# Statistics and scales of the 22 late chunks of node features: taken in the first part of the filter stage

**Profiler page.** One profiled execution on the slowest core, in us unless ns is written; L12 is line 12 of the kernel. 1 busy time (PEld: TensorE's weight loads), 2 busy tenths in 40 slices (PEclk: granted clock), 3 DMA queues, 4 the chain that ended last, 5 costly groups with the idle time before them and its releaser, 6 DMA issues. The chain is left out here.

```text
span 7154.4 us, 145414 instructions
## 1 busy us (share of the span) xinstructions
PE 4363.1 (61%) x28573; PEld 3510.4 (49%) x28573; DVE 3852.7 (54%) x11981; ACT 2920.5 (41%) x7788; POOL 5380.8 (75%) x5313
## 2 busy tenths in 40 slices
PE   2888888878888887645555555555444444444444
PEld 1666666667777763444444444444333333333333
DVE  8888888868888877645555555555211111111111
ACT  2666666654444446523333333333222222222222
POOL 6777777778888885577777777777677777777777
PEclk9999999999999998756666666666555555555555
DMA  4666666579988878633333333333211111111112
GB/s 110 189 179 181 180 178 162 149 169 189 189 189 189 187 157 270 208 87 105 105 105 105 105 104 105 104 105 103 66 55 56 56 56 56 56 56 56 56 56 54
DMA packets 688198, 873.33 MB, mean 122 GB/s; under 512 B 132159, under 2 KB 512839, under 8 KB 687791
## 3 DMA queue, kind: packets, MB, share of 16 engines
q1 hardware_dynamic: 446068, 530.23, 26.4%
q0 software_dynamic: 239488, 340.85, 20.5%
q10 hardware_dynamic: 2544, 1.21, 0.1%
HBM read 615.80 MB, written 255.96 MB: 122 GB/s over the span
## 5 line engine op out<-in xcount | busy, mean ns | idle before, releaser
L1904 POOL DMA_INDIRECT got<-table_dram,cidx x3328 | 3154.1, 948 | 1056.9 <-issue 1001.4
L1952 PE MATMUL bank<-got,share 128*128 128x128 f32 x6656 | 1618.9, 420 | 1827.6 <-DMA got<-table_dram,cidx 1731.8
L1952 PEld LDWEIGHTS bank<-got,share 128*128 128x128 f32 x6656 | 1398.1, 311 | 1971.6 <-issue 1782.4
L2006 ACT ACTIVATE share<-cto_node,etcol 128x128 f32<-128x128 bf16 x3328 | 1081.8, 395 | 2772.9 <-PE bank L1952 2114.5
L1534 POOL DMA_INDIRECT msg_dram<-total,idx x1008 | 985.7, 978 | 335.5 <-issue 316.3
L1548 POOL DMA_INDIRECT acc_dram<-total,idx x656 | 1035.0, 1578 | 209.2 <-issue 173.1
L307 DVE SCALAR_TENSOR_TENSOR xs<-bank,mask_hi,xs 128x128 f32 x416 | 145.8, 351 | 1681.6 <-PE bank L1952 1681.6
L1127 PEld LDWEIGHTS bank<-w,soft 128*128 128x128 f32 x3328 | 441.3, 193 | 63.6 <-issue 48.7
L1127 PE MATMUL bank<-w,soft 128*128 128x128 f32 x3328 | 442.0, 276 | 0.0
L1118 PE MATMUL bank<-edges_t,w 128*128 128x512 f32 x832 | 429.6, 598 | 2.4 <-DVE soft L1358 2.4
L1226 ACT ACTIVATE edges_t<-bank 128x512 f32<-128x512 f32 x416 | 247.4, 595 | 421.4 <-PE bank L1112 419.9
(11 more groups left out here) (262 smaller groups left out, 7854.1 us busy)
## 6 DMA issues: line engine op xcount, KB each, us to landing
edges<-in_edge_attr SPq DMA_DIRECT2D x415, 256.0 KB
unit<-msg_dram SPq DMA_DIRECT2D x616, 129.0 KB
clow<-rows_dram SPq DMA_DIRECT2D x416, 128.0 KB
got<-table_dram,cidx POOLq DMA_INDIRECT x3328
table_dram<-made SPq DMA_DIRECT2D x98, 512.0 KB, 3.7
table_dram<-umade SPq DMA_DIRECT2D x98, 512.0 KB, 2.9
low<-rows_dram SPq DMA_DIRECT2D x164, 256.0 KB
win<-split_dram SPq DMA_DIRECT2D x416, 96.0 KB
```

What stands on the lines that cost most here:

```text
L1904: pool.indirect_dma_start(got[k][:, j, :], None, g.table_dram[which][:, :], bass.IndirectOffsetOnAxis(ap=idx[k][:, j:j + 1], axis=0)).then ...
L1952: ins = nc.tensor.matmul(window[k], share[k][:, j, :], got[ka][:, j, :], start=j == 0, stop=j == TG - 1)
L2006: ins = nc.scalar.activation(share[k][:, j, :], to_node[k][:, :, j], ACT.Copy, scale=g.etcol[:, bass.ds(s.at(share_lag) * TG + j, 1)])
```

**Timings so far.**

- time, median of 3: 7149.98 us (7145.58 to 7157.79)
- the profiled execution: 7156.16 us
- its span: 7154.4 us
- busy PE / DVE / ACT / POOL over the span: 61% / 54% / 41% / 75%

**Reference program.**

```python
h = jnp.maximum(_layernorm(x), 0.0)          # (x - m) / sqrt(v + eps), per node
# first layer: filter of the edge attributes, times the gathered node, summed by destination
f = (softplus(edge_attr @ W1 + b1) - log(2)) @ W2 + b2
x = x + segment_sum(h[dst] * f, src)
h = jnp.maximum(_layernorm(x), 0.0)
# second layer: two relational convolutions, with a relu between them
x = x + rgcn(relu(rgcn(h, basis1, ...)), basis2, ...)
```

**Modification.** VectorE takes the statistics of the 66 late blocks (`bn_stats`), their variances and scales no longer in `prepare` but in the filter stage, three blocks at a time, in the 8 steps of each late chunk: statistics behind step 0, ScalarE's square root behind step 1, reciprocal and shift behind step 2. The split work of a chunk moves from steps 0 to 3 to steps 3 to 6, and its store from step 6 to step 1 of the next 8. The number of early and late chunks (11 and 22) stays what it was. The node features are loaded in two transfers and a remainder, and VectorE's other work in `prepare` is laid out anew between the early chunks. Each hunk is shown without most of its unchanged lines; left out are renamed counts and the program for graphs that don't fit the windows.

```diff
@@ -42,6 +42,9 @@
 CHUNK_STEPS = 8
+CHUNK_ACT = 1 + CB + 2
+CHUNK_STATS = CB + 6
+CHUNK_DVE = CHUNK_STATS + 2 + 2
 
@@ -143,10 +146,10 @@
         self.NCH = self.NBX // CB
-        self.NEARLY = max(self.NCH // 3, self.NCH - TG * self.NCLEAR // CHUNK_STEPS)
+        self.NEARLY = max(self.NCH // 3, self.NCH - TG * self.NCLEAR // CHUNK_STEPS + 1)
         self.NLATE = self.NCH - self.NEARLY
         self.NLS = self.NLATE * CHUNK_STEPS
-        assert 2 * CHUNK_STEPS <= self.NLS <= TG * self.NCLEAR
+        assert 2 * CHUNK_STEPS <= self.NLS <= TG * self.NCLEAR - CHUNK_STEPS
         self.NSET = self.NG - self.NA - UNIT_LAG
@@ -332,10 +335,9 @@
     LAG = 2
-    PART = NCH // 3
     WIDE = (QP - 1) // 32 * 32
     PIECES = 3 if WIDE else 2
-    bounds = [0, PART * CB, 2 * PART * CB, NBX]
+    bounds = [0, NEARLY * CB, NBX]
     NTA, NMAIN, NFIX = g.NTA, g.NMAIN, g.NFIX
...
@@ -448,11 +450,11 @@
                     sp.dma_start(ids[k][0:WIDE, :], ap[0:WIDE * EQ].rearrange("(q e) -> q e", e=EQ)).then_inc(s_ids[k], 16)
-            for k in range(3):
+            for k in range(2):
                 to = min(bounds[k + 1], NBLK - 1)
                 sp.dma_start(g.xs[:, bounds[k]:to, :], x_main[:, bounds[k]:to, :]).then_inc(s_x[k], 16)
             sp.wait_ge(s_pads, 1)
-            sp.dma_start(g.xs[0:x_rest, NBLK - 1, :], x[(NBLK - 1) * P:N, :]).then_inc(s_x[2], 16)
+            sp.dma_start(g.xs[0:x_rest, NBLK - 1, :], x[(NBLK - 1) * P:N, :]).then_inc(s_x[1], 16)
 
@@ -472,11 +474,10 @@
             sp.dma_start(span_b[:, :, :], g.span_dram.partition_broadcast(P)).then_inc(s_span_in, 16)
-            for c in range(PART):
+            for c in range(NEARLY):
                 store(c)
             store_rows()
-            for c in range(PART, NEARLY):
-                store(c)
+            sp.wait_ge(s_x[1], 32)
             sp.wait_ge(s_rows, 12 * 16)
@@ -492,7 +493,7 @@
             nc.gpsimd.iota(bin_i[:, :], [[1, P]], base=0, channel_multiplier=0).then_inc(s_iota, 1)
-            nc.gpsimd.iota(ready_i, [[CB * P, NG // CHUNK_STEPS], [0, CHUNK_STEPS]], base=(CB * NEARLY - 1) * P - 1,
+            nc.gpsimd.iota(ready_i, [[CB * P, NG // CHUNK_STEPS], [0, CHUNK_STEPS]], base=(CB * NEARLY - CB - 1) * P - 1,
                            channel_multiplier=0).then_inc(s_iota, 1)
@@ -559,15 +560,10 @@
             for c in range(NEARLY):
-                if c == PART:
-                    act.wait_ge(s_norm, 4)
                 split_chunk(c)
-                if c == PART - 3:
-                    deviation(1)
             for c in range(NEARLY - LAG, NEARLY):
                 second_part(c)
             columns(2)
-            deviation(2)
 
...
@@ -850,36 +846,29 @@
             split_chunks(0, 2)
-            moments(1)
+            constants()
             split_chunks(2, 3)
-            variance(1)
+            low_bits()
             split_chunks(3, 4)
-            constants()
+            source_blocks()
             split_chunks(4, 5)
-            low_bits()
+            count_slabs(0, 2)
             split_chunks(5, 6)
-            source_blocks()
+            bin_constants()
             split_chunks(6, 8)
-            count_slabs(0, 2)
+            count_slabs(2, 4)
             split_chunks(8, 9)
-            bin_constants()
-            split_chunks(9, PART)
-            scales(1)
-            split_chunks(PART, NEARLY)
-            count_slabs(2, 4)
+            bin_masks()
+            split_chunks(9, NEARLY)
+            count_slabs(4, 6)
             for c in range(NEARLY - LAG, NEARLY):
                 third_part(c)
-            bin_masks()
-            count_slabs(4, 6)
             to_floats(2)
             count_slabs(6, len(slabs))
-            moments(2)
+            duplicates()
             bin_sums()
             bin_picks()
-            variance(2)
-            duplicates()
             group_bases()
-            scales(2)
             histogram()
@@ -918,6 +907,8 @@
         chunk_rest = pieces[1][:, 0:CB * F].rearrange("p (b f) -> p b f", f=F)
+        chunk_bn = unit[3][:, :, :, :].rearrange("p m k f -> p (m k f)")[:, 0:CB * 6].rearrange("p (b s) -> p b s", s=6)
+        chunk_tmp = unit[3][:, :, :, :].rearrange("p m k f -> p (m k f)")[:, CB * 6:CB * 7]
         chunk_split = pieces[2].bitcast(BF16)[:, 0:CB * 3 * F].rearrange("p (b k f) -> p b k f", k=3, f=F)
...
@@ -1037,16 +1028,16 @@
                     m = s.use(CHUNK_STEPS, 0)
-                    if s.slot(CHUNK_STEPS, 0) == 2:
+                    late = s.live(CHUNK_STEPS, NA)
+                    if late and s.slot(CHUNK_STEPS, 0) == 4:
                         need(sp, s_chunk_out, m * 16)
                         apart(sp, g.gate)
                     clearing_step(s)
-                    if s.slot(CHUNK_STEPS, 0) == 6:
-                        store_chunk(m)
-
-                run_span(sp, 0, g.NLS, 0, chunk_step, CHUNK_STEPS, CHUNK_STEPS)
-                sp.wait_ge(s_chunk_out, g.NLATE * 16)
-                run_span(sp, g.NLS, TG * g.NCLEAR, 0, clearing_step, 0)
+                    if late and s.slot(CHUNK_STEPS, 0) == 1:
+                        store_chunk(m + -1)
+
+                run_span(sp, 0, g.NLS, CHUNK_STEPS, chunk_step, CHUNK_STEPS, CHUNK_STEPS)
+                run_span(sp, g.NLS + CHUNK_STEPS, TG * g.NCLEAR, 0, clearing_step, 0)
                 run_span(sp, TG * g.NCLEAR, NA, 2, step, min(2 * UNROLL, NA - TG * g.NCLEAR))
@@ -1246,21 +1237,27 @@
 
+            def chunk_deviation(m):
+                rstd = g.rstd[:, bass.ds((m + g.NEARLY) * CB, CB)]
+                act.wait_ge(s_chunk_dve, m * CHUNK_DVE + CHUNK_STATS)
+                apart(act, g.gate)
+                nc.scalar.activation(rstd, rstd, ACT.Sqrt, bias=g.eps[:, 0:1]).then_inc(s_chunk_act, 1)
+
             def chunk_first(m):
                 for b in range(CB):
                     at = (m + g.NEARLY) * CB + b
                     if b == 0:
-                        need(act, s_chunk_dve, m * 2)
+                        act.wait_ge(s_chunk_dve, m * CHUNK_DVE + CHUNK_STATS + 2)
                         apart(act, g.gate)
                     nc.scalar.activation(chunk_h[:, b, :], g.xs[:, bass.ds(at, 1), :].rearrange("p a f -> p (a f)"), ACT.Relu,
                                          bias=g.shift[:, bass.ds(at, 1)], scale=g.rstd[:, bass.ds(at, 1)]).then_inc(s_chunk_act, 1)
                 need(act, s_chunk_out, m * 16)
                 apart(act, g.gate)
-                act.wait_ge(s_chunk_act, m * (CB + 2) + CB)
+                act.wait_ge(s_chunk_act, m * CHUNK_ACT + 1 + CB)
                 nc.scalar.activation(chunk_split[:, :, 0, :], chunk_h[:, :, :], ACT.Copy).then_inc(s_chunk_act, 1)
 
             def chunk_second(m):
-                act.wait_ge(s_chunk_dve, m * 2 + 1)
+                act.wait_ge(s_chunk_dve, m * CHUNK_DVE + CHUNK_STATS + 3)
                 nc.scalar.activation(chunk_split[:, :, 1, :], chunk_rest[:, :, :], ACT.Copy).then_inc(s_chunk_act, 1)
@@ -1279,9 +1276,11 @@
                     step(s)
-                    if s.slot(CHUNK_STEPS, 0) == 0:
+                    if s.slot(CHUNK_STEPS, 0) == 1:
+                        chunk_deviation(s.use(CHUNK_STEPS, 0))
+                    if s.slot(CHUNK_STEPS, 0) == 3:
                         chunk_first(s.use(CHUNK_STEPS, 0))
-                    if s.slot(CHUNK_STEPS, 0) == 2:
+                    if s.slot(CHUNK_STEPS, 0) == 5:
                         chunk_second(s.use(CHUNK_STEPS, 0))
...
@@ -1362,14 +1363,45 @@
 
+            def chunk_moments(m):
+                at = bass.ds((m + g.NEARLY) * CB, CB)
+                for b in range(CB):
+                    to = v.bn_stats(chunk_bn[:, b, :], g.xs[:, bass.ds((m + g.NEARLY) * CB + b, 1), :].rearrange("p a f -> p (a f)"))
+                    to.then_inc(s_chunk_dve, 1)
+                mean_e, sq_e, mean_o, sq_o = (chunk_bn[:, :, k] for k in (1, 2, 4, 5))
+                rstd, shift = g.rstd[:, at], g.shift[:, at]
+                done = m * CHUNK_DVE + CB
+                dve.wait_ge(s_chunk_dve, done)
+                apart(dve, g.gate)
+                v.tensor_tensor(chunk_tmp, mean_e, mean_o, ALU.subtract).then_inc(s_chunk_dve, 1)
+                v.tensor_tensor(rstd, sq_e, sq_o, ALU.add).then_inc(s_chunk_dve, 1)
+                v.tensor_tensor(shift, mean_e, mean_o, ALU.add).then_inc(s_chunk_dve, 1)
+                dve.wait_ge(s_chunk_dve, done + 1)
+                apart(dve, g.gate)
+                v.tensor_tensor(chunk_tmp, chunk_tmp, chunk_tmp, ALU.mult).then_inc(s_chunk_dve, 1)
+                dve.wait_ge(s_chunk_dve, done + 4)
+                apart(dve, g.gate)
+                v.tensor_scalar(chunk_tmp, chunk_tmp, 0.25, None, ALU.mult).then_inc(s_chunk_dve, 1)
+                dve.wait_ge(s_chunk_dve, done + 5)
+                apart(dve, g.gate)
+                v.scalar_tensor_tensor(rstd, rstd, 1.0 / F, chunk_tmp, ALU.mult, ALU.add).then_inc(s_chunk_dve, 1)
+
+            def chunk_scale(m):
```

(35 more changed lines are left out.)

**Outcome.** New time over old: 1.1299, so slower.

| | before | after |
|---|---|---|
| time, median | 7149.97 us (8 runs, 7145.58 to 7161.02) | 8082.28 us (8 runs, 8075.25 to 8085.14) |
| span of the profiled execution | 7154.4 us | 8079.3 us |
| ratio | 1 | 1.1299, 95% interval 1.1287 to 1.1311 |

The kernel became 13.0% slower. Where the 925 us between the two spans lie can be read from four points in time of either trace: the first VectorE operation of the filter stage, the first and the last indirect store of the adding steps, and the end.

The account below looks back on a forecast made before the run. The prediction took GpSimd's indirect stores to pace the filter stage and summed 7150 - 6.5 (first stage) + 11 (late chunks) = 7154.5 us. It predicted 7155 us, range 7139 to 7195 us.

Parts of the forecast that it names:

- the number of table loads: Filter stage, ScalarE: each chunk's square root takes a 1.28 us load and another to return, 2.8 us with the root.
- strongest other side: Filter stage: table loads and VectorE's chain in series, 5.5 us against 3.1 us slack; 22 chunks lose 2.4 us each, 7197 us.
- The slack that the forecast worked with: Filter stage: VectorE waits 0.39 us a step for a free message buffer, 3.1 us per 8 steps, while GpSimd sets the pace.
- The first stage: About 18 us leave VectorE, but GpSimd's weight expansion then ends the stage near 146 us, shortening it by about 6.5 us.
- the fast stretch: First stage: GpSimd's 0.60 us an operation beside VectorE's statistics, against a 1.13 us mean, would be lost.
- lost 11 us in the late chunks: Filter stage: effective delay of 3.5 to 4 us a chunk against 3.1 us slack, 0.5 us lost 22 times.
- the three statistics and eight small operations of a chunk: VectorE, 8 filter-stage steps: three block statistics at 0.6 us and eight small dependent operations at about 2 us, an estimate.

**Why the prediction was wrong.**

**The main cause.** A square root on ScalarE in the loop of the filter stage made the compiler put a table load ahead of every exponential and every logarithm of all 416 steps. The change has 852 loads of 1.28 us in these steps, the kernel before none. With one line that asks for the combined set again behind each root the kernel took 7150.56 us instead of 8082.28 us; the kernel before with an unused square root added in each late chunk, and nothing moved, took 8007.59 us instead of 7145.96 us.

**The step that failed: the number of table loads.** The forecast counted two loads for each of the 22 late chunks, one for the root and one to bring the other table back, 44 in all, and its strongest other side had the same 44. It took "back" to mean the set that holds both the exponential and the logarithm. That set was there before because one line ahead of the loops asks for it by hand: the filter stage's only load stood at that line (the kernel without the line was not run). With the root in the loop, so I read the order of the loads, the compiler no longer knows what is loaded at the loop's head, and from there on picks a set for each function singly. The trace shows the outcome and not the choice: the two loads alternate in every step, of the storing and of the adding part, and a single request by hand between the parts takes out the 328 of the second (7536.96 us). What the compiler goes by was not tested. The Trainium skill's page "ScalarE: Activation LUTs", section "Table sets: the hidden batching unit", says that the root lies in another set than the exponential, and that a logarithm followed by an exponential costs one load, since one set has both. The first agrees with the 22 loads ahead of the roots; the second holds in the kernel before, and not after the change, where such a pair took two loads in every step.

**Why it costs that much in the storing steps.** GpSimd's four indirect stores, 1.27 us each with issue, allow 5.1 us a step. ScalarE was busy for 530.9 us of 800 us before, 3.4 us a step; two loads add 2.57 us, and 6.0 us is more than the stores' pace. The trace has 6.8 us a step (1716.7 us for 252), and ScalarE busy for 706.0 of 800 us, 6.0 us in each of some 117 steps. The other 0.8 us are nearly all waits for TensorE's results (50.6 and 36.8 us in the same 800 us). With the root alone, unused, and no statistics moved, the storing steps took 1624.8 us: 307 of the 399 us lost there come from the loads (and the unused root), the other 92 us from the moved work once ScalarE sets the pace. The slack that the forecast worked with, 0.39 us a step of VectorE's waiting for a free message buffer, was read rightly: with the loads cut to 44, the moved work fitted into it and GpSimd's stores kept setting the pace.

**Why it costs even more in the adding steps.** There ScalarE isn't full (983.9 of 1770 us), but the loads lie in a ring that closes once a step. In the timeline after the change, from one `soft` on VectorE to the next:

```profile
2509.40 0.75 DVE L1359 SCALAR_TENSOR_TENSOR soft<-bank,neg_b,log1p 128x512 f32<-128x512 f32 x1 [3.68 <-ACT log1p L1233]
2510.22 0.29 DVE L1461 TENSOR_TENSOR xs<-xs,bank 128x128 f32 x1
2510.56 3.10 PE L1200 MATMUL bank<-unit,unit_hot 128*128 128x128 f32 x16 [3.03 <-DVE xs L1461]
2513.45 1.06 PE L1103 MATMUL bank<-ident,edges 128*128 128x128 f32 x4
2514.55 0.60 ACT L1217 ACTIVATE edges_t<-bank 128x512 f32<-128x512 f32 x1 [4.15 <-PE bank L1103]
2515.59 0.69 ACT L1223 ACTIVATE log1p<-bank,b1c 128x512 f32<-128x512 f32 x1 [0.44 <-PE bank L1109]
2516.30 1.28 ACT L1228 ACT_TABLE_LOAD   x1
2517.59 0.63 ACT L1228 ACTIVATE log1p<-log1p 128x512 f32<-128x512 f32 x1
2518.24 1.28 ACT L1233 ACT_TABLE_LOAD   x1
2519.53 0.63 ACT L1233 ACTIVATE log1p<-log1p 128x512 f32<-128x512 f32 x1
2520.20 0.75 DVE L1359 SCALAR_TENSOR_TENSOR soft<-bank,neg_b,log1p 128x512 f32<-128x512 f32 x1 [3.25 <-ACT log1p L1233]
```

Logarithm, `soft`, the fourth `xs` sum behind it on VectorE, the matmuls of the units that wait for that sum, the transposes of the next edges behind them on TensorE, and ScalarE again: 10.80 us a round, as the stores say (1770.6 us for 164 steps). Before, GpSimd's four stores of 1.55 us and 0.3 us set the pace, 7.4 us, and the ring fitted into it. The loads add 2.57 us to the ring, and the wait makes TensorE slow. It stands idle while ScalarE loads the second table and takes the logarithm, and the matmuls behind the gap run at a lower clock. Windows of the same step (start:end, length, busy time and instructions of PE, weight load, DVE, ACT, POOL, then the granted clock, DMA share, GB/s), the gap, then the unit matmuls and the transposes:

```profile
2507.60:2510.50 2.90, 0.00 (x0) 0.00 (x0) 1.03 (x3) 2.79 (x5) 0.09 (x1) 1.00 0.84 215
2510.50:2512.50 2.00, 1.94 (x12) 1.94 (x13) 1.80 (x7) 0.00 (x0) 0.00 (x0) 0.71 0.46 113
2512.50:2514.50 2.00, 2.00 (x11) 2.00 (x11) 1.74 (x6) 0.00 (x0) 1.69 (x2) 0.50 0.00 0
```

Behind 2.9 us without a matmul the granted clock is 0.71 and then 0.50, the level of 1.2 GHz. The same matmuls before the change, behind a gap of 0.85 us, and the window of them:

```profile
2007.53 2.05 PE L1209 MATMUL bank<-unit,unit_hot 128*128 128x128 f32 x16 [0.85 <-DVE xs L1425]
2009.42 0.60 PE L1112 MATMUL bank<-ident,edges 128*128 128x128 f32 x4
...
2007.50:2009.50 2.00, 1.97 (x17) 1.97 (x18) 1.78 (x5) 0.00 (x0) 1.70 (x2) 1.00 0.97 227
```

The 16 unit matmuls took 3.10 us against 2.05 us before the change, and the four transposes 1.06 us against 0.60 us. That is 1.5 us in the ring on top of the loads. Without the two the round would be 10.80 - 2.57 - 1.5 = 6.7 us, an estimate, and fit into the stores' 7.4 us. With one request for the combined set ahead of the adding steps, both went together: the stretch took 1240.4 us, at a mean granted clock of 0.98. The clock's share was not measured apart from the loads.

**The first stage: right way, 6.5 us forecast, 10.0 us measured.** The statistics of 66 blocks left VectorE, and it ended 15.6 us earlier (18 forecast). That GpSimd's weight expansion would then end the stage was right. That it would be 4.5 us late, having lost the fast stretch beside VectorE's statistics (0.60 us an operation against a mean of 1.13 us), was not: it ended at 142.6 us instead of 141.5 us. The 0.60 us was nothing special to the statistics: over the whole stage before the change the median of the same 48 operations was 0.65 us; the mean of 1.13 us comes from a few long ones, up to 8.8 us (from 97.8 us on), beside VectorE's long bf16 comparisons, and those stayed in the stage.

**The moved work: it fits, and gains nothing.** The forecast lost 11 us in the late chunks against 6.5 us won, for 7155 us. With the combined set asked for again behind each root, which cuts the loads to two a chunk, the kernel took 7150.56 us, a ratio to before of 1.0008 (0.9999 to 1.0017). With the root taken as the exponential of half the logarithm, and so no load in any step, it took 7149.64 us, 1.0004 (0.9995 to 1.0012). On VectorE the three statistics and eight small operations of a chunk, forecast at 2.6 us, added 1.6 us of busy time (with two loads a chunk it was busy for 702.0 of 800 us, before for 671.4 us, in some 157 steps). So the loads around the roots cost nothing that shows where ScalarE has idle time, and the 10 us of the first stage are mostly given back in the storing steps: 8 us in the profiled execution of either kernel. That this lies near the forecast's 7155 us is luck in part, as neither the gain (10.0 us, not 6.5) nor the way of the loss was right. In the kernel without loads the 8 us lie in the stores themselves, not in waits ahead of them. GpSimd's 1008 stores before the change, then in that kernel:

```profile
L1534 POOL DMA_INDIRECT msg_dram<-total,idx x1008 | 985.7, 978 | 335.5 <-issue 316.3
L1577 POOL DMA_INDIRECT msg_dram<-total,idx x1008 | 993.9, 986 | 325.0 <-issue 312.8
```

In that kernel they lay between 161.1 and 1460.9 us, 8.3 us longer than the 1291.5 us of before, and their busy time grew by 8.2 us, 8 ns each. Of the idle time, 28.6 us before the change and 18.2 us in that kernel stand ahead of the first store; the rest is 306.9 and 306.8 us. What makes a store longer was not tried. These 8 us rest on one profiled execution of each kernel, and the runs of the kernel before alone lie between 7140.35 and 7164.46 us.

**The range.** It ended at 7195 us and so left out the forecast's own strongest other side, 7197 us; neither reached toward a load in every step.

**What to carry to other kernels.**

Before a function goes into a loop of ScalarE, look up which table set it needs, which set the functions already in that loop need together, and whether the loads in the trace are few only because a set was asked for by hand. Then count the table loads over the whole kernel and not only beside the new call, since a function in one loop can change them in a later loop that nobody edited; a second request by hand behind the odd function, or the same value by functions of the loaded set, was worth 932 us of 8082 here. Moved into the idle time of a stage that GpSimd paced, the work cost about 8 us here, and 92 us once ScalarE set the pace; so the waits have to be read again once the pace may change. It won nothing either, since the shortened stage ended on another engine and the stores gave back most of the rest.

**What the runs showed of the hardware.**

- A table load took 1283 ns at every place, ahead of the exponential, the logarithm and the root alike. The idle time ahead of the 415 loads at the exponential was 7.4 us in all, 0.02 us each, and the function began 0.01 us behind the load. The Trainium skill's page "ScalarE: Activation LUTs", section "What ACT_TABLE_LOAD costs", has about 1283 ns for the load, which agrees, and about 1380 ns for a drain beside it, of which these loads show nothing.
- With one gap of some 3 us in TensorE's work in each step of 10.8 us, the granted clock fell to 0.71 and then 0.50 in the matmuls behind it, and the adding steps' mean was 0.81. Before the change, behind a gap of 0.85 us, it was 1.00, and the mean of the adding steps 0.98; with the loads gone from these steps alone it was 0.98 again.
- GpSimd's float32 tensor-by-scalar operations on 128x128 took 0.60 us beside VectorE's statistics, 0.65 us in the median and 1.13 us in the mean of the first stage. Single ones took up to 8.8 us while VectorE compared bf16 tiles of 128x2048. Taking 12.9 us of statistics out from beside them made them end only 1.1 us later.
- The same 1008 indirect stores of GpSimd took 978 ns in the mean before the change and 986 ns with the moved work beside them and no table loads, 8.2 us in all, in one profiled execution of each.
